# The last attention step's sum over keys: two fp16 parts from VectorE, and one pair of its probability tiles added by VectorE

**Profiler page.** The page is one execution under the profiler, slowest core; times in us unless marked ns, Lnnn a source line. Parts: engine busy times, 40 slices in busy tenths (PEclk is TensorE's granted clock), DMA queues, the critical chain, the costliest instruction groups (busy, mean ns, idle before and its releaser), DMA issues.

```text
span 328.0 us, 6101 instructions
## 1 busy us (share of the span) xinstructions
PE 321.8 (98%) x2219; PEld 217.4 (66%) x2219; DVE 252.2 (77%) x398; ACT 213.7 (65%) x310; POOL 271.0 (83%) x183
## 2 busy tenths in 40 slices
PE   7899999999999999999999999999999999999996
PEld 7686665574847475666657484757594649888785
DVE  6989579988869796979687796969666366589475
ACT  2575678584949484766758595959543745587963
POOL 5749999998968996998888888879798799688663
PEclk9999999999999999999999999999999999999999
DMA  4370001111020211011010101110101115300431
GB/s 142 98 201 0 2 0 22 32 20 32 4 64 4 49 20 34 5 33 34 18 34 19 34 18 36 18 33 5 36 10 28 32 6 176 113 2 0 154 124 48
DMA packets 23730, 14.28 MB, mean 44 GB/s; under 512 B 13579, under 2 KB 18889, under 8 KB 23701
## 3 DMA queue, kind: packets, MB, share of 16 engines
q1 hardware_dynamic: 23405, 13.76, 15.8%
q10 hardware_dynamic: 296, 0.13, 0.1%
HBM read 13.15 MB, written 0.74 MB: 42 GB/s over the span
## 4 chain that ended last, share of the span: by engine, by line
PE 94%; DVE 3%; DMA 1%; ACT 1%; POOL 1%; issue 0%; DVEq 0%; ACTq 0%
PE xo L602 24%; PE sc L578 22%; PE sc L487 6%; PE sc L488 5%; PE sc L489 5%; PE mx L528 3%; PE xo L528 3%; PE sc L588 2%; PE mx L704 2%; PE xo L704 2%; PE sc L602 2%; PE mx L487 2%; PE mx L488 2%; PE mx L489 2%; PE xo L613 1%; PE mx L817 1%
## 5 line engine op out<-in xcount | busy, mean ns | idle before, releaser
L1567 POOL TENSOR_TENSOR psum_acc<-psum_acc,probs 111x1024 f32<-111x1024 f32 x40 | 98.6, 2466 | 5.0
L951 ACT ACTIVATE probs<-sc 111x1024 f32<-111x1024 f32 x94 | 93.5, 1027 | 11.5 <-PE sc L588 6.7
L578 PE MATMUL sc<-q_pair,k_pair 64*111 64x512 f32 x564 | 85.6, 408 | 0.0
L602 PE MATMUL xo<-probs,v_sb 111*64 111x512 f32 x360 | 80.6, 596 | 0.0
L1160 DVE TENSOR_REDUCE part_max<-mx 128x4 f32<-128x888 f32 x48 | 51.6, 1076 | 34.5 <-PE mx L528 34.3
L602 PEld LDWEIGHTS xo<-probs,v_sb 111*64 111x64 f32 x360 | 24.5, 137 | 44.1 <-issue 43.1
L578 PEld LDWEIGHTS sc<-q_pair,k_pair 64*111 64x111 f32 x564 | 42.3, 171 | 14.5 <-issue 3.9
L1567 POOL TENSOR_TENSOR psum_acc<-probs 111x1024 f32<-111x1024 f32 x16 | 38.3, 2396 | 15.4 <-ACT probs L951 15.1
L1160 DVE TENSOR_REDUCE part_max<-xo 128x4 f32<-128x888 f32 x45 | 48.7, 1082 | 0.8
L955 ACT COPY o_t<-xo 128x512 f32<-128x512 f32 x15 | 8.8, 587 | 54.4 <-PE xo L602 54.4
L1574 POOL TENSOR_TENSOR psum_acc<-psum_acc,normed 111x1024 f32<-111x1024 f32 x12 | 28.6, 2381 | 12.7 <-DVE normed L1182 12.7
(11 more groups left out here) (301 smaller groups left out, 647.9 us busy)
## 6 DMA issues: line engine op xcount, KB each, us to landing
spread<-score_rows SPq DMA_DIRECT2D x16, 256.0 KB, 5.0
recips<-recip_rows SPq DMA_DIRECT2D x30, 128.0 KB, 2.9
w_raw<-in_L_ffn_W SPq DMA_DIRECT2D x8, 128.0 KB, 2.3
wv_raw<-in_L_xattn_Wkv SPq DMA_DIRECT2D x4, 128.0 KB, 2.5
wout_sb<-in_L_xattn_Wout SPq DMA_DIRECT2D x1, 512.0 KB
wqk_raw<-in_L_xattn_Wq SPq DMA_DIRECT2D x7, 64.0 KB, 1.9
wqk_raw<-in_L_xattn_Wkv SPq DMA_DIRECT2D x7, 64.0 KB, 2.4
x_tok<-in_x SPq DMA_DIRECT2D x2, 128.0 KB, 2.4
```

The costliest lines, as they stand in the source:

```text
L578: mm = pe.matmul(tile_ps(s, kt)[0:KP, h, :], k_pair[r, s % QKB, k_part, at], q_pair[r, s % QKB, q_part, :], start=(fresh and k_part + q_pa ...
L602: mm = pe.matmul(out_ps(s)[h * HD:(h + 1) * HD, :], v_sb[0:KP, s // 2 % 2, kt, at:at + HD], probs[0:KP, e % RING, h, :], start=(kt == 0), ...
L951: act.activation(probs[0:KP, e % RING, :, :], tile_ps(s, kt)[0:KP, :, :], ACT.Exp).then_inc(exp_done, 1)
L1567: pool.tensor_tensor(psum_acc[0:KP, s % 2, :, :], first, probs[0:KP, e % RING, :, :], ALU.add) \
```

**Starting point.**

- median of 3 runs: 329.94 us (329.82 to 330.46)
- profiled execution, its time: 329.84 us
- its span: 328.0 us
- TensorE matmul busy: 321.8 us (98%)
- VectorE, ScalarE, GpSimd busy: 252.2 us (77%), 213.7 us (65%), 271.0 us (83%)
- granted TensorE clock: full (1.0)
- chain that ended last: TensorE 94%, VectorE 3%, DMA, ScalarE and GpSimd 1% each

**Reference program.**

```python
x = layernorm(x); q = lat @ Wq; kv = concat([x, lat]) @ Wkv          # inside the attention
dots = einsum('bhid,bhjd->bhij', q, k) * scale
attn = softmax(dots, axis=-1)        # the sum over keys is what the change touches
out = einsum('bhij,bhjd->bhid', attn, v)
...
x = x + attention(...)
x = x + experts(layernorm(x))        # relu(xm @ W1 + b1) @ W2 + b2, times the gate's scores
```

**Patch.**

`total` of the last step stands at the same place of TensorE's order (`TOTAL_AT` = 1, after `layer_one(1)`), but takes four fp16 matmuls with 64 columns of ones each, over `acc_hi` and `acc_lo`, instead of two fp32 matmuls over `psum_acc`. VectorE writes both parts, after all of GpSimd's additions: first a copy to fp16, then, once that is done, the difference. The last step joins `PAIRED`: VectorE adds its third and fourth tiles into `pair_sum`, ahead of the gate of batch 0, and GpSimd does four additions instead of five (tiles 1 and 2, the pair, tile 5, tile 6).

```diff
--- before.py
+++ after.py
@@ -54,11 +54,12 @@
 LAG = 2
 ON_POOL = range(5, 15)
 SB = 3
+TOTAL_AT = 1
 SCALED = B * E - 3
 NORMED0 = QT + CT
 RSTDS = B + 2
 VARS = 2 * B + 1
-PAIRED = range(2, STEPS - 2)
+PAIRED = (*range(2, STEPS - 2), STEPS - 1)
 X_HALVES = [slice(0, N // 2), slice(N // 2, N)]
 
 
@@ -614,10 +615,11 @@
                                            start=True, stop=True)
                     mm.then_inc(sum_ready, 1)
                     return
-                pe.wait_ge(added, adds(s + 1))
-                for h in range(2):
-                    mm = pe.matmul(bank[h * HD:(h + 1) * HD, :], ones[0:KP, :], psum_acc[0:KP, s % 2, h, :],
-                                   start=True, stop=True)
+                pe.wait_ge(acc_lo_done, STEPS)
+                for i, part in enumerate((acc_hi, acc_lo)):
+                    for h in range(2):
+                        mm = pe.matmul(bank[h * HD:(h + 1) * HD, :], ones_h[0:KP, :], part[0:KP, h, :],
+                                       start=(i == 0), stop=(i == 1))
                 mm.then_inc(sum_ready, 1)
 
             def keep_awake(times, bank=sc[:, 1, 1, 0:P]):
@@ -879,7 +881,7 @@
                 layer_one(g)
                 if g == 0:
                     turn_scores(0)
-                if g == 1:
+                if g == TOTAL_AT:
                     pe.wait_ge(exp_done, STEPS * KT)
                     total(s)
                 if g == 6:
@@ -1180,6 +1182,13 @@
                 else:
                     dve.wait_ge(norm_turned, 5)
                 dve.tensor_tensor(pair_sum[0:KP], probs[0:KP, (e - 1) % RING, :, :], probs[0:KP, e % RING, :, :],
+                                  ALU.add).then_inc(pair_added, 1)
+
+            def add_last_pair():
+                dve.wait_ge(exp_done, KT * (STEPS - 1) + 4)
+                dve.wait_ge(added, adds(STEPS - 2))
+                at = KT * (STEPS - 1) + 2
+                dve.tensor_tensor(pair_sum[0:KP], probs[0:KP, at % RING, :, :], probs[0:KP, (at + 1) % RING, :, :],
                                   ALU.add).then_inc(pair_added, 1)
 
             def sum_low(s):
@@ -1402,10 +1411,15 @@
             sum_low(STEPS - 2)
             split_x2(0)
             compact_reciprocal(STEPS - 3)
+            add_last_pair()
             gate_start(0)
             gate_end(0)
             compact_reciprocal(STEPS - 2)
-            dve.wait_ge(added, adds(STEPS - 1) + 1)
+            dve.wait_ge(added, adds(STEPS))
+            dve.wait_ge(sum_ready, STEPS - 1)
+            chained(dve.tensor_copy(acc_hi[0:KP, :, :], psum_acc[0:KP, (STEPS - 1) % 2, :, :]))
+            dve.tensor_tensor(acc_lo[0:KP, :, :], psum_acc[0:KP, (STEPS - 1) % 2, :, :], acc_hi[0:KP, :, :],
+                              ALU.subtract).then_inc(acc_lo_done, 1)
             for g in range(B * E):
                 if g >= SCALED:
                     scale_hidden(g)
@@ -1573,6 +1587,18 @@
                 to = psum_acc[0:KP, s % 2, :, :]
                 pool.tensor_tensor(to, to, pair_sum[0:KP], ALU.add).then_inc(added, 1)
 
+            def gather_last():
+
+                to = psum_acc[0:KP, (STEPS - 1) % 2, :, :]
+                pool.wait_ge(pair_added, pairs(STEPS))
+                pool.wait_ge(added, adds(STEPS - 1) + 1)
+                pool.tensor_tensor(to, to, pair_sum[0:KP], ALU.add).then_inc(added, 1)
+                for i, kt in enumerate((KT - 2, KT - 1)):
+                    e = (STEPS - 1) * KT + kt
+                    pool.wait_ge(exp_done, e + 1)
+                    pool.wait_ge(added, adds(STEPS - 1) + 2 + i)
+                    pool.tensor_tensor(to, to, probs[0:KP, e % RING, :, :], ALU.add).then_inc(added, 1)
+
             def normalise(s):
                 pool.wait_ge(o_copied, s + 1)
                 if s == STEPS - 1:
@@ -1618,8 +1644,8 @@
             rstd_x1(0)
             pool.wait_ge(normed_ready, NORMED0 + QT)
             normalise(STEPS - 4)
-            for kt in range(1, KT):
-                gather(STEPS - 1, kt)
+            gather(STEPS - 1, 1)
+            gather_last()
             for g in range(B * E):
                 low_first(g)
                 if g in ON_POOL:
```

**Outcome.** About level: a run takes 0.29% more time than it did.

The changed kernel takes 331.08 us (median of 16 runs, 330.52 to 331.43), the kernel before 330.23 us (median of 16 runs, 329.63 to 331.25). The ratio is 1.0029, 95% interval 1.0021 to 1.0036: slower by 0.7 to 1.2 us, about 0.96 us by the ratio (the two medians differ by 0.85 us). The time lies above the range of the prediction, 329.4 to 330.8 us, and the change is larger than the 0.2% that the prediction called no change. Of the 1.08 us between the forecast time and the measured one, 0.29 us is not the change's: the forecast started from the median of 3 runs of the kernel before, 329.94 us, and 16 runs gave 330.23 us.

The account below looks back on a forecast made before the run. The prediction took TensorE's stream as the bound: 0.5 us saved on the last sum against a new stall of 0.2 to 0.9 us, ending 0.3 us earlier to 0.4 us later. Forecast 330.0 us, no measurable change, range 329.4 to 330.8 us.

Parts of the forecast that it names:

- TensorE sets the time: From the last step's score matmuls into the experts, the unbroken chain of waits runs through TensorE; only its stream counts.
- The sum in fp16 saves 0.5 us of TensorE: Last step's sum: four fp16 matmuls, estimated at 0.55 us, replace two fp32 ones of 1.08 us.
- VectorE's pair ends at 260.3 us, GpSimd's last addition at 267.8 us: Last step's additions: VectorE's pair takes 1.2 to 1.7 us; GpSimd then does three at 2.48 us, ending 1.6 us earlier.
- The copy takes 0.6 to 1.1 us: VectorE's first operation before the last sum; no like in the profile, 1.2 us as upper bound.
- The subtraction takes 1.2 to 1.5 us, so the parts are ready by 270.5 us at the latest: VectorE's difference after the copy, before the last sum; parts ready at 269.7 to 270.5 us.
- the forecast's 0.2 to 0.9 us: TensorE's predicted stall ahead of the last sum while VectorE makes the parts, instead of none before.
- The strongest way to a slower kernel: VectorE's three new operations run long beside GpSimd: stall about 2 us, 331.5 us; slower by over 0.2% given 0.18.

**Why the prediction was wrong.**

**The main cause.** The forecast was 330.0 us and no change beyond 0.2%. The kernel became slower, by 0.29% (interval 0.21 to 0.36%, about 0.96 us), because TensorE stands still for 1.55 us ahead of the last step's sum, and the fp16 form of the sum gives back only 0.53 us. It waits for VectorE's second part, the difference `acc_lo`. That subtraction took 2.18 us, from 268.69 to 270.87 us, and about 1.1 us of it was a wait: GpSimd had begun `relu_lo`, its first operation for the experts, 0.25 us earlier (268.44 to 269.79 us), and the two do not run side by side. With the one order added that GpSimd's `relu_lo` comes after the subtraction, the subtraction took 1.23 us, TensorE's stall fell to 0.59 us, and the kernel took the time of the kernel before (ratio 1.0000, interval 0.9991 to 1.0009). With the subtraction cut to an eighth of its columns it still took 1.25 us and ended 0.14 us after `relu_lo`: there is a wait for the whole of GpSimd's operation, not a lower rate.

The Trainium skill, page "SBUF — State Buffer", section "Who interferes with whom", states this as a lock on a port pair that the two engines share: a VectorE instruction with two inputs in SBUF and a GpSimd instruction that reads SBUF exclude each other, and "Issue order, not op shape, decides who blocks." The 1.25 us for an eighth of the work agree. VectorE's copy does not, in the kernel with the fp16 parts alone: it started ahead of four GpSimd operations, and they all went before it (6.09 us).

Step by step:

- **TensorE sets the time.** This was right. TensorE's stall less its saving is 1.02 us, and the measured loss is 0.96 us.
- **The sum in fp16 saves 0.5 us of TensorE** (0.55 us by an estimate, instead of 1.08 us). This was right: 0.55 us, from 271.02 to 271.57 us.
- **VectorE's pair ends at 260.3 us, GpSimd's last addition at 267.8 us.** This was right: 260.35 and 267.82 us. The pair itself was 1.68 us long and ended 1.08 us after GpSimd's first addition (256.87 + 2.40 = 259.27 us), so it had waited for GpSimd too, inside the range that was allowed for it. The pair alone, with the fp32 sum kept, left the time as it was (ratio 0.9997, interval 0.9987 to 1.0006).
- **The copy takes 0.6 to 1.1 us.** This was right, at the low end: 0.65 us.
- **The subtraction takes 1.2 to 1.5 us, so the parts are ready by 270.5 us at the latest.** This is the step that failed: 2.18 us, ready at 270.87 us, and a stall of 1.55 us where at most 0.9 us was forecast. With GpSimd's `relu_lo` held back, the stall of 0.59 us lay inside the forecast's 0.2 to 0.9 us. I took the lowest and the median duration of the 15 earlier subtractions (1.18 and 1.46 us) for the operation's price, and left their maximum of 2.44 us to the unlikely case. But 5 of the 15 took 2.39 to 2.44 us, 8 took 1.42 to 1.46 us and 2 took 1.18 and 1.22 us, and the spread was not luck. In the kernel before, one subtraction that began inside a GpSimd addition, and one that was ahead of GpSimd's operation:

```profile
90.96 2.38 POOL L1567 TENSOR_TENSOR psum_acc<-psum_acc,probs 111x1024 f32<-111x1024 f32 x1
92.00 2.42 DVE L1187 TENSOR_TENSOR acc_lo<-psum_acc,acc_hi 111x1024 f16<-111x1024 f32 x1
...
252.91 1.22 DVE L1187 TENSOR_TENSOR acc_lo<-psum_acc,acc_hi 111x1024 f16<-111x1024 f32 x1
253.07 2.22 POOL L1583 TENSOR_TENSOR o_t<-o_t,recips 128x512 f32<-128x512 f32 x1 [1.23 <-DVE normed L1139]
```

The first ends 1.08 us after the addition (94.42 against 93.34 us), as in the changed kernel; the second takes its own 1.2 us, and GpSimd's multiplication takes 2.22 us instead of 1.28 us. What the subtraction would meet could be read beforehand, from when GpSimd would be at work in the new schedule: its `relu_lo` waits for ScalarE's `relu_hi`, ready at 268.43 us in the kernel before, and for GpSimd's own additions. With these over at 267.8 us instead of 269.4 us, `relu_lo` moves to 268.4 us, into the very time in which VectorE is to make the parts. The gain of 1.6 us that moving the pair brought to GpSimd put its next operation in front of VectorE's.
- **The strongest way to a slower kernel**, VectorE's operations at their long end, was told, with a stall of about 2 us, at 331.5 us and as unlikely. It came true in one of its three operations, the difference (the copy took its short 0.65 us), with a stall of 1.55 us and 331.08 us; I gave it too little weight, because I took it as a matter of spread and did not work it out from the schedule.

The exclusion stood in the trace of the kernel before also on an operation too small to be looked at: VectorE's addition of 8 elements took 0.16 us with GpSimd idle, and 1.07 us when it met one of GpSimd's additions, ending with it. In the changed kernel it took 2.10 us and ended at 267.85 us, with GpSimd's last addition (267.82 us). There it may have cost the path a little: the reciprocal behind it began at 267.88 us and the copy at 268.00 us, 0.18 us after GpSimd's last addition, against 0.03 us in the kernel with the fp16 parts alone, where the small addition was long over.

The two parts of the change need each other. With the fp16 parts alone, and all five additions left to GpSimd, the kernel took 339.08 us (ratio 1.0274, interval 1.0258 to 1.0291): VectorE's copy met a GpSimd that did not pause for 5.6 us, took 6.09 us, and left TensorE idle for 7.80 us. What the pair buys is that GpSimd has a gap of 0.62 us at 267.82 us, in which the copy gets in.

Even without the wait, the change has nothing to win at this place: a stall of 0.59 us against a saving of 0.53 us. Two operations in a row on VectorE, 0.65 and 1.2 us, replace one read of `psum_acc` by TensorE. Whether a later place of the sum in TensorE's order would gain anything, no run shows.

**What to carry to other kernels.**

Where GpSimd works from SBUF, the price of a VectorE operation with two inputs in SBUF was its own time plus what was left of the GpSimd operation that it met (the subtraction, the pair and the small addition here), and that of the copy could be several of GpSimd's operations, so look up in the trace what GpSimd does at that moment, and what it will do there once the change has moved it. The wide spread between the lowest and the highest duration of operations of one shape was such a wait here, and a very small operation that took a microsecond showed it most plainly. If the VectorE operation is on the critical path, one wait on GpSimd's side, where there is slack, can give the time back (here about 0.96 us), and a change that frees GpSimd earlier can cost time by starting its next operation in front of VectorE's.

**What the runs showed of the hardware that was not expected.**

- VectorE's copy from fp32 to fp16 in SBUF, 111 x 1024, takes 0.65 us with GpSimd idle at its start; the two-input operation of the same size 1.23 us.
- The copy doesn't take its turn after one GpSimd operation. With GpSimd at work without a gap it waited for five operations in a row, 6.09 us in all, and GpSimd's sixth took 1.18 us instead of 0.73 us. The two-input subtraction got in after the first one (2.18 us in all), and GpSimd's next operation then took 2.26 us instead of 1.28 us. Why the two differ in this no run here shows.
- Not every VectorE operation waits. While GpSimd was in its second addition in the changed kernel (260.43 to 262.80 us), VectorE's one-input reciprocal of 4 elements took 0.18 us at 261.74 us.
- After TensorE had been idle for 7.80 us, its granted clock was 0.50 (the level of 1.2 GHz) for 4.2 us, with matmuls of 0.63 us instead of 0.40 us; after the idle time of 1.55 us in the changed kernel they stayed at 0.40 us.
